# Merging the first experts' sums, a layer norm and the query/key/value projections into one phase

## Chip, cores and metric

One core of one Trainium2 chip. The metric is device time in microseconds (us); the time before is the median of 3 runs.

## What is computed

Two transformer layers on x of 4 batches x 512 tokens x 256 features, float32. Each layer is x = x + attention(layernorm(x)), then x = x + experts(layernorm(x)). The part around the change is the end of the first layer and the start of the second:

```python
out = jnp.einsum('nec,ne->nc', y, w_tok)      # first experts: 2 of 8 per token, weighted sum
x = x + out
x = x + _L1_attn_ref(_layernorm(x, axis=-1), L1_attn_w_qkv, L1_attn_w_out)
# in _L1_attn_ref
qkv = x @ w_qkv                               # 256 -> 3 * 256
qkv = qkv.reshape(b, s, 3, HEADS, HEAD_DIM)   # 16 heads of 16
q, k, v = (qkv[:, :, 0], qkv[:, :, 1], qkv[:, :, 2])
```

## The kernel before

x stays in SBUF (all_x, 16 tiles of 128 tokens, 4 tiles to a batch). The work is a row of phases. Each phase is a Block: every engine gets its own instruction list, waits on semaphores inside it, and all engines meet at its end before the next phase starts. The order on an engine is the order in which the code issues; nothing reorders it. The phases around the change, in order:

1. **experts_phase** (L1178) for the first layer. 40 slot tiles of 128 token rows are gathered from DRAM by POOL (L921), run through up and down matmuls, and each result tile is put by POOL to choice_outs in DRAM at its token's place (L1233). SP waits until all puts have landed (L1249), then loads the two chosen experts' rows of each batch into l0me_picked (8 DMAs, L1253). DVE adds them, weighted, to all_x: 8 instructions to a batch, 32 in all (L1378).
2. **layernorm_phase** "ln2" (L137). For each batch: DVE statistics (4 BN_STATS L180, 4 aggregates L184, one add L188), ACT square root (L224), DVE scales (reciprocal L194, offset L197), ACT normalize (4 instructions, L232), PE turns the result by 8 transposes into 2 of 4 PSUM banks (L261), ACT copies the high part (2 instructions, L239), DVE subtracts the low part (2 instructions, L203). SP loads w_qkv and w_out at the start of this phase (L1403, L1408).
3. **project1_phase** (L1434). ACT and DVE split w_qkv into a high and a low part (L1500, L1501, L1522, L1524). PE then projects batch by batch (L1474): values by 24 matmuls, then four query/key chunks of 128 features by 6 matmuls each (L1484). Every product is three matmuls of high and low parts (L49 to L51). Each of the 16 query/key chunks is cut into three bf16 parts: first (ACT, L1514), rest (DVE, L1534), second (ACT, L1497), third (DVE, L1528), and SP stores it to qk_parts in DRAM, 384 KB (L1459). There are four places for parts; chunk n waits for the landing of store n - 4. Second and third of chunk n are issued only after first and rest of chunk n + 1. POOL waits for first of chunk 5 (L1468) and then issues the first stack load: 16 DMAs of 128 KB from qk_parts to l_qs and l_ks (L1428).
4. **attention1_phase** (L1540) starts when all 16 stores have landed.

The lines that gate PE in the projection:

```python
pe.wait_ge(w_split, 2)                            # L1473, once
if b: pe.wait_ge(values_read, 2 * b + j - 1)      # L1477
if b: pe.wait_ge(rest_ready, 4 * (b - 1) + j + 1) # L1486
```

The second layer's experts use the same experts_phase with out_dram given; there SP also stores the output.

Of the kernel before, what the change touches and what calls it, by code (L numbers as in the profile page):

```python
# [5 lines left out]

# [7 lines left out]
F32R = mybir.dt.float32r  # L14
# [122 lines left out]
def layernorm_phase(nc, tag, signals, call, x_sb, ident, xnT, rows_dram=None, loads=None, x_loaded=None):  # L137

    with ExitStack() as ctx:
        m = Memory(nc, ctx, tag)
        stats = m.sb("stats", [P, TILES, 6])
        moments = m.sb("moments", [P, TILES, 2])
        std = m.sb("std", [P, TILES])
        rstd = m.sb("rstd", [P, TILES])
        offset = m.sb("offset", [P, TILES])
        places = 2 if rows_dram is None else BATCH
        xn = m.sb("xn", [P, places, BT, DM])  # L150
        rows_stored = m.sem("rows_stored") if rows_dram is not None else None
        turned = [m.ps(f"turned{i}") for i in range(4)]

        chain, var_ready, std_ready, scale_ready, xn_ready, turned_ready, high_ready, low_ready = signals
        chained, batches, turns = call * LN_CHAIN, call * BATCH, call * DK * BATCH
        block = ctx.enter_context(nc.Block())

        @block.sync
        def _(sp):
            if loads:  # L160
                loads(sp)
            if rows_dram is not None:
                for b in range(BATCH):
                    sp.wait_ge(xn_ready, batches + b + 1)
                    sp.dma_start(rows_dram[b * SEQ:(b + 1) * SEQ, :].rearrange("(t p) d -> p t d", p=P),
                                 xn[:, b % places, :, :]).then_inc(rows_stored, 16)
            if rows_dram is not None:
                sp.wait_ge(rows_stored, 16 * BATCH)

        @block.vector  # L170
        def _(dve):
            count = [chained]

            def statistics(b):

                tiles = range(b * BT, (b + 1) * BT)
                if x_loaded:
                    dve.wait_ge(x_loaded[b], 16)
                for t in tiles:
                    dve.bn_stats(stats[:, t, :], x_sb[:, t, :]).then_inc(chain, 1)  # L180
                for t in tiles:
                    count[0] += 1
                    dve.wait_ge(chain, count[0])
                    dve.bn_aggr(moments[:, t, :], stats[:, t, :]).then_inc(chain, 1)  # L184
                count[0] += BT
                dve.wait_ge(chain, count[0])
                cols = slice(b * BT, (b + 1) * BT)
                dve.tensor_scalar(std[:, cols], moments[:, cols, 1], LN_EPS, None, ALU.add).then_inc(var_ready, 1)  # L188

            def scales(b):  # L190

                cols = slice(b * BT, (b + 1) * BT)
                dve.wait_ge(std_ready, batches + b + 1)
                dve.reciprocal(rstd[:, cols], std[:, cols]).then_inc(chain, 1)  # L194
                count[0] += 1
                dve.wait_ge(chain, count[0])
                dve.scalar_tensor_tensor(offset[:, cols], moments[:, cols, 0], -1.0, rstd[:, cols], ALU.mult,  # L197
                                         ALU.mult).then_inc(scale_ready, 1)

            def low_parts(b):  # L200
                for k in range(DK):
                    dve.wait_ge(high_ready, turns + DK * b + k + 1)
                    dve.tensor_tensor(xnT[1][:, k, b * SEQ:(b + 1) * SEQ], turned[(DK * b + k) % 4][:, :],  # L203
                                      f32(xnT[0][:, k, b * SEQ:(b + 1) * SEQ]),
                                      ALU.subtract).then_inc(low_ready, 1)
# [3 lines left out]
            scales(0)  # L209
            statistics(2)  # L210
            scales(1)
            statistics(3)
            scales(2)
            low_parts(0)
            scales(3)
            for b in range(1, BATCH):
                low_parts(b)

        @block.scalar
        def _(act):  # L220
            def root(b):
                cols = slice(b * BT, (b + 1) * BT)
                act.wait_ge(var_ready, batches + b + 1)
                act.activation(std[:, cols], std[:, cols], ACT.Sqrt).then_inc(std_ready, 1)  # L224

            def normalize(b):
                act.wait_ge(scale_ready, batches + b + 1)
                if b >= places:
                    act.wait_ge(turned_ready, turns + DK * (b - places + 1))
                for t in range(BT):  # L230
                    i = b * BT + t
                    last = act.activation(xn[:, b % places, t, :], x_sb[:, i, :], ACT.Identity, bias=offset[:, i:i + 1],  # L232
                                          scale=rstd[:, i:i + 1])
                last.then_inc(xn_ready, 1)

            def high_parts(b):
                for n in range(DK * b, DK * (b + 1)):
                    act.wait_ge(turned_ready, turns + n + 1)
                    act.copy(xnT[0][:, n % DK, b * SEQ:(b + 1) * SEQ], turned[n % 4][:, :]).then_inc(high_ready, 1)  # L239

            root(0)
            root(1)
            normalize(0)
            root(2)
            normalize(1)
            root(3)
            normalize(2)
            high_parts(0)
            normalize(3)
            for b in range(1, BATCH):  # L250
                high_parts(b)

        @block.tensor
        def _(pe):
            for n in range(DK * BATCH):
                b, k = divmod(n, DK)
                pe.wait_ge(xn_ready, batches + b + 1)
                if n >= 4:
                    pe.wait_ge(low_ready, turns + n - 3)
                for t in range(BT):  # L260
                    last = pe.transpose(turned[n % 4][:, t * P:(t + 1) * P],  # L261
                                        xn[:, b % places, t, k * P:(k + 1) * P], ident[:, :])
                last.then_inc(turned_ready, 1)
# [645 lines left out]
class Dispatch:  # L909


    def __init__(self, m, mix):
# [5 lines left out]
        self.loaded = [mix.own(f"rows_loaded{i}") for i in range(RING)]  # L918

# [258 lines left out]
def experts_phase(nc, mix, loads, up, up_split, down_high, to, rows_dram, outs_dram, ident, x_sb, out_dram=None):  # L1178
# [4 lines left out]
    with ExitStack() as ctx:  # L1183
        m = Memory(nc, ctx, mix.tag + "e")
        rows, loaded = to.rows, to.loaded
        picked_cols = BATCH * 2 * BT * DM
        if mix.experts * DK * UP >= picked_cols:
            picked = f32(loads.up[:, :, :, :]).rearrange("p e k n -> p (e k n)")[:, 0:picked_cols]
        else:
            picked = m.sb("picked", [P, picked_cols])[:, :]  # L1190
        picked = picked.rearrange("p (b j t d) -> p b j t d", b=BATCH, j=2, t=BT)
# [7 lines left out]
        stored = [mix.own(f"stored{i}") for i in range(RING)]  # L1199
# [47 lines left out]
        def _(sp):  # L1247
            for i in range(RING):
                sp.wait_ge(stored[i], 16 * STEPS)  # L1249
            for b in range(BATCH):  # L1250
                for j in range(2):
# [711 lines left out]
```

## Time and profile before

| | |
|---|---|
| median of 3 runs | 1560.69 us (1559.98 to 1562.33) |
| profiled execution, its own time | 1559.74 us |
| span of its profile | 1558.0 us |
| mean granted TensorE clock | 0.918 of full |
| PE busy | 1263.6 us (81%), 8658 instructions |
| DVE busy | 1048.4 us (67%), 2721 instructions |
| ACT busy | 882.9 us (57%), 2306 instructions |
| POOL busy | 561.6 us (36%), 814 instructions |

The page gives busy times of each engine over the whole span; PE is TensorE's matmuls, PEld its weight loads, which overlap them. The time of a run is some 1.7 us above the span of the profile. Times in the views below count from the start of the span.

### The profile page before, as it was taken

The numbers are of one execution on the slowest core, as the hardware profiler recorded it, in microseconds if no ns is written. First come the engines' busy times: TensorE is split into PE (matmuls) and PEld (weight loads), VectorE is DVE, ScalarE is ACT, GpSimd is POOL, SyncE is SP. The second block draws the span as 40 slices with busy tenths as digits, with TensorE's granted clock in tenths as the row PEclk, the third lists the DMA queues.
The fourth block names the chain that finished last, engine by engine and source line by source line (L and its number), as shares of the span: only waits on it lengthen the run. The fifth ranks groups of instructions, "written<-read, shape, count | busy, mean of one in ns | idle before, by whom it ended". The sixth has DMA issues, their size and how long they took to land. (4 is left out here: it accounts for less than half of the span.)

```text
span 1558.0 us, 28759 instructions
## 1 busy us (share of the span) xinstructions
PE 1263.6 (81%) x8658; PEld 1104.9 (71%) x8659; DVE 1048.4 (67%) x2721; ACT 882.9 (57%) x2306; POOL 561.6 (36%) x814
## 2 busy tenths in 40 slices
PE   4799999999999999999528863868888886518993
PEld 3798989899998989998416752747666765307882
DVE  6576767767676767777565436578888886595444
ACT  5455656556565656555525544577777785435551
POOL 4122322323132322322026750264545552055772
PEclk9899999999999999999758995979999999558996
DMA  4000000000000000000232343655544400822335
GB/s 132 1 21 1 21 2 20 0 20 0 0 20 0 20 0 20 0 1 1 75 101 75 101 134 89 196 88 67 65 63 63 54 0 1 257 37 72 102 103 192
DMA packets 73275, 86.39 MB, mean 55 GB/s; under 512 B 6992, under 2 KB 65792, under 8 KB 73216
## 3 DMA queue, kind: packets, MB, share of 16 engines
q1 hardware_dynamic: 64000, 60.49, 16.8%
q0 software_dynamic: 9216, 25.18, 5.2%
q8 instruction: 30, 0.49, 0.1%
q14 instruction: 29, 0.24, 0.0%
HBM read 61.52 MB, written 24.12 MB: 55 GB/s over the span
## 5 line engine op out<-in xcount | busy, mean ns | idle before, releaser
L452 POOL TENSOR_TENSOR l0a_probs<-l0a_probs,a_inverse 128x128 f32<-128x128 f32 x64 | 25.7, 402 | 512.8 <-DVE a_inverse L759 512.8
L661 ACT ACTIVATE l0a_probs<-a_score,a_shift 128x128 f32<-128x128 f32 (+3 forms) x256 | 134.2, 527 | 70.1 <-DVE a_shift L754 64.3
L1725 ACT ACTIVATE a_probs<-a_score,a_shift 128x128 f32<-128x128 f32 (+3 forms) x256 | 134.7, 535 | 26.3 <-DVE a_shift L1797 25.2
L1814 DVE TENSOR_TENSOR a_pT_lo<-a_turn,a_pT_hi 128x384 fp32r<-128x384 f32 (+1 forms) x192 | 113.7, 594 | 46.0 <-ACT a_pT_hi L1736 46.0
L749 DVE CUSTOM_DVE_ANT_0 a_score<-a_score,l0c_causal_row 128x128 f32<-128x128 f32 (+3 forms) x256 | 123.3, 502 | 4.2 <-PE a_score L51 1.6
L767 DVE TENSOR_TENSOR a_pT_lo<-a_turn,a_pT_hi 128x384 fp32r<-128x384 f32 (+1 forms) x192 | 114.8, 599 | 13.7 <-ACT a_pT_hi L671 12.1
L671 ACT CAST a_pT_hi<-a_turn 128x384 fp32r<-128x384 f32 (+1 forms) x192 | 97.3, 511 | 42.1 <-PE a_turn L542 41.2
L1736 ACT CAST a_pT_hi<-a_turn 128x384 fp32r<-128x384 f32 (+1 forms) x192 | 93.4, 530 | 37.2 <-PE a_turn L1641 37.2
L1797 DVE TENSOR_REDUCE a_shift<-a_score 128x1 f32<-128x128 f32 (+3 forms) x256 | 111.6, 477 | 4.3 <-PE a_score L1633 4.3
L1607 POOL TENSOR_SCALAR a_probs<-a_probs,a_inverse 128x256 f32<-128x256 f32 (+2 forms) x192 | 110.2, 592 | 0.0
L454 POOL TENSOR_SCALAR l0a_probs<-l0a_probs,a_inverse 128x256 f32<-128x256 f32 (+2 forms) x192 | 109.8, 590 | 0.0
L1641 PE MATMUL a_turn<-all_ident,a_probs 128*128 128x128 f32 x640 | 103.9, 278 | 5.8 <-POOL a_probs L1607 5.0
L542 PE MATMUL a_turn<-l0c_to_order,l0a_probs 128*128 128x128 f32 x640 | 101.9, 274 | 5.9 <-POOL l0a_probs L454 5.9
L1632 PE MATMUL a_score<-l_ks,l_qs 128*128 (+4 forms) x256 | 72.8, 312 | 34.8 <-ACT a_probs L1725 24.9
L722 DVE SCALAR_TENSOR_TENSOR a_qT_lo<-a_proj,a_bias_all,a_qT_hi 128x256 fp32r<-128x256 f32 x128 | 56.0, 479 | 60.8 <-ACT a_qT_hi L645 60.8
L49 PE MATMUL a_score<-a_kT_hi,a_qT_hi 128*128 128x128 f32 (+3 forms) x256 | 93.8, 366 | 1.8 <-DVE a_qT_lo L722 1.8
L542 PEld LDWEIGHTS a_turn<-l0c_to_order,l0a_probs 128*128 128x128 f32 x640 | 79.2, 140 | 21.7 <-POOL l0a_probs L454 6.7
L645 ACT ACTIVATE a_qT_hi<-a_proj,a_bias_all 128x256 fp32r<-128x256 f32 x128 | 53.8, 472 | 69.3 <-PE a_proj L51 69.3
L1649 PE MATMUL a_out<-a_pT_hi,a_both_parts 128*128 128x512 f32 (+3 forms) x256 | 80.0, 323 | 9.5 <-DVE a_oT_lo L1803 9.1
L49 PE MATMUL a_proj<-a_wv_hi,l_xnT_hi 128*128 128x256 f32 x256 | 78.1, 305 | 7.4 <-DVE a_kT_lo L722 6.8
L261 PE MATMUL ln_turned<-all_ident,ln_xn 128*128 128x128 f32 x128 | 31.3, 425 | 64.9 <-ACT ln_xn L232 49.9
L49 PE MATMUL a_out<-a_pT_hi,a_v_hi 128*128 128x512 f32 (+3 forms) x256 | 80.3, 314 | 4.3 <-DVE a_pT_lo L767 4.2
(369 smaller groups left out, 4602.7 us busy)
## 6 DMA issues: line engine op xcount, KB each, us to landing
l_qs<-qk_parts SPq DMA_DIRECT2D x56, 128.0 KB, 4.5
l_ks<-qk_parts SPq DMA_DIRECT2D x56, 128.0 KB, 8.1
qk_parts<-p_parts SPq DMA_DIRECT2D x16, 384.0 KB, 2.7
l1f_up_lo<-in_L_ffn_w_dram SPq DMA_DIRECT2D x4, 1408.0 KB, 12.3
token_rows<-ln_xn SPq DMA_DIRECT2D x8, 512.0 KB, 2.8
l0me_picked<-choice_outs SPq DMA_DIRECT2D x8, 512.0 KB, 7.4
l1f_up_lo<-choice_outs SPq DMA_DIRECT2D x8, 512.0 KB, 7.4
all_x<-in_L_attn_x_dram SPq DMA_DIRECT2D x4, 512.0 KB, 5.7
```

The lines of the kernel that those rows point to most:

```text
L49: pe.matmul(out, sh, mh, start=start, stop=False)
L454: last = pool.tensor_scalar(rows, rows, by, 1.0, ALU.mult, ALU.mult)
L542: last = pe.transpose(turn_bank[group % 2][:, col:col + P], probs[u % 2][:, TRI[i] + k * P:TRI[i] + (k + 1) * P], to_order[:, :])
L661: last = act.activation(probs[u % 2][:, TRI[i]:TRI[i] + (i + 1) * P], score_bank[bank][:, col:col + (i + 1) * P], ACT.Exp, bias=shift[:, u ...
L671: act.copy(pT[0][:, at:at + width], turn_bank[group % 2][:, 0:width]).then_inc(turn_high, 1)
L749: last = dve.tensor_tensor_reduce(out=rows, in0=rows, in1=causal_row[:, SEQ - (i + 1) * P:], scale=1.0, scalar=LOWEST, op0=ALU.add, op1=AL ...
L767: dve.tensor_tensor(pT[1][:, at:at + width], turn_bank[group % 2][:, 0:width], f32(pT[0][:, at:at + width]), ALU.subtract).then_inc(turn_r ...
L1607: last = pool.tensor_scalar(rows, rows, by, 1.0, ALU.mult, ALU.mult)
L1641: last = pe.transpose(turn_bank[group][:, col:col + P], probs[v % 4][:, TRI[i] + k * P:TRI[i] + (k + 1) * P], ident[:, :])
L1725: last = act.activation(probs[u % 4][:, TRI[i]:TRI[i] + (i + 1) * P], score_bank[bank][:, col:col + (i + 1) * P], ACT.Exp, bias=shift[:, u ...
L1797: last = dve.reduce_max(shift[:, u % 4, c:c + 1], score_bank[bank][:, col:col + (i + 1) * P], AX.X, negate=True)
L1814: dve.tensor_tensor(pT[v % 2][1][:, at:at + width], turn_bank[group][:, 0:width], f32(pT[v % 2][0][:, at:at + width]), ALU.subtract).then_ ...
```

## The change

The first experts' sums, the layer norm "ln2" and the projections become one phase, join_phase, which takes the place of the end of experts_phase, of the third layernorm_phase and of project1_phase. The layer norm's steps become methods of a class LayerNorm (statistics, scales, low_parts on DVE; root, normalize, high_parts on ACT; turn on PE); the other layer norms call them in the order they had. In join_phase the layer norm has 2 PSUM banks instead of 4, beside the 6 of the projections. Core of the diff:

```diff
-def project1_phase(nc, loads, stacks, xnT, parts_dram, values):
+def join_phase(nc, mix, up, to, outs_dram, x_sb, ident, ln_signals, call, loads, stacks, xnT, parts_dram, values):
...
+        picked = rows_picked(up)
+        norm = LayerNorm(m, ln_signals, call, x_sb, ident, xnT, [m.ps(f"turned{i}") for i in range(DK)], 2)
...
         @block.sync
         def _(sp):
+            for i in range(RING):
+                sp.wait_ge(to.stored[i], 16 * (mix.slot_tiles // RING))
+            for b in range(BATCH):
+                load_picked(sp, picked, outs_dram, b, picked_loaded[b])
...
         @block.gpsimd
         def _(pool):
-            pool.wait_ge(first, 6)
+            pool.wait_ge(stored[0], 16)
+            pool.wait_ge(stored[1], 16)
             stacks.load(pool, 0, stacks.first_loaded)
...
         @block.tensor
         def _(pe):
-            pe.wait_ge(w_split, 2)
-            for b in range(BATCH):
+            def project(b):
+                pe.wait_ge(norm.low_ready, norm.turns + DK * (b + 1))
...
+            norm.turn(pe, 0)
+            norm.turn(pe, 1)
+            pe.wait_ge(w_split, 2)
+            project(0)
+            norm.turn(pe, 2)
+            project(1)
+            norm.turn(pe, 3)
+            project(2)
+            project(3)
...
         @block.scalar
+            act.wait_ge(raw_loaded, 16)
+            act.activation(w[0][:, :, 0:DM], raw[:, :, 0:DM], ACT.Identity, scale=SCALE1).then_inc(w_high, 1)
+            act.copy(w[0][:, :, DM:], raw[:, :, DM:]).then_inc(w_high, 1)
+            norm.root(act, 0)
+            norm.normalize(act, 0)
+            norm.root(act, 1)
+            norm.high_parts(act, 0)
+            norm.normalize(act, 1)
+            norm.root(act, 2)
+            norm.high_parts(act, 1)
+            values_of(0)
+            norm.normalize(act, 2)
+            norm.root(act, 3)
+            parts_of(0)
+            norm.high_parts(act, 2)
+            norm.normalize(act, 3)
+            values_of(1)
+            parts_of(1)
+            norm.high_parts(act, 3)
+            for b in (2, 3):
+                values_of(b)
+                parts_of(b)
...
         @block.vector
             dve.wait_ge(w_high, 2)
...
+            sums(0)
+            statistics(0)
+            sums(1)
+            norm.scales(dve, 0)
+            statistics(1)
+            sums(2)
+            norm.scales(dve, 1)
+            norm.low_parts(dve, 0)
+            statistics(2)
+            sums(3)
+            norm.scales(dve, 2)
+            norm.low_parts(dve, 1)
+            statistics(3)
+            norm.scales(dve, 3)
+            parts_of(0)
+            norm.low_parts(dve, 2)
+            parts_of(1)
+            norm.low_parts(dve, 3)
+            parts_of(2)
+            parts_of(3)
```

sums(b) is the loop of L1372 to L1379 for one batch. values_of(b) and parts_of(b) hold the instructions of the old loops for one batch. picked has four places of one batch each in the up-projection weights of the first experts (two in the high, two in the low part), which the experts no longer need; before it was a tile of its own. In experts_phase:

```diff
         @block.sync
         def _(sp):
-            for i in range(RING):
-                sp.wait_ge(stored[i], 16 * STEPS)
-            for b in range(BATCH):
...
+            if next_loads:
+                next_loads(sp)
             if out_dram is not None:
+                for i in range(RING):
+                    sp.wait_ge(stored[i], 16 * STEPS)
```

next_loads issues the loads of w_qkv (one DMA) and w_out (8 DMAs) as the first thing SP does in the first layer's experts phase. In the second layer's experts phase the loads, sums and stores stay as they were.

## Rows read from the trace of the kernel before

**Rows 1.** Stretches: PE, PEld, DVE, ACT, POOL busy us (instructions), PEclk, DMA share, GB/s.
```profile
952.00:966.00 14.00, 7.81 (x32) 6.27 (x32) 7.91 (x26) 11.01 (x25) 0.00 (x0) 0.50 0.05 8
...
969.40:975.00 5.60, 5.60 (x25) 5.60 (x26) 0.00 (x0) 0.74 (x3) 0.00 (x0) 0.50 0.00 0
...
980.00:1006.00 26.00, 25.31 (x145) 21.74 (x144) 12.67 (x20) 13.83 (x32) 8.50 (x16) 1.00 0.82 232
1006.00:1017.00 11.00, 1.16 (x7) 0.66 (x6) 5.68 (x9) 5.21 (x10) 0.00 (x0) 0.65 0.64 215
```

**Rows 2.** Timeline: start us, us, engine, line, operation [idle before]: last put to first statistics.
```profile
925.00 0.97 POOL L1233 DMA_INDIRECT choice_outs<-l0me_outs,l0f_put_at  x1 [0.30 <-issue]
927.50 6.97 SPq L1253 DMA_DIRECT2D l0me_picked<-choice_outs  x8
932.97 13.25 DVE L1378 SCALAR_TENSOR_TENSOR all_x<-l0me_picked,l0f_share,all_x 128x256 f32<-128x256 f32 x32 [10.05 <-DMA l0me_picked<-choice_outs]
946.50 0.37 SPq L1403 DMA_DIRECT2D l_w_qkv<-in_L_attn_w_qkv_dram  x1
...
946.54 1.40 DVE L180 BATCH_NORM_STATS2 ln_stats<-all_x 128x6 f32<-128x256 f32 x4 [0.33 <-PEq L1183]
```

**Rows 3.** Timeline of the second layer norm's phase, single steps of a batch.
```profile
948.34 1.40 DVE L180 BATCH_NORM_STATS2 ln_stats<-all_x 128x6 f32<-128x256 f32 x4
...
950.13 0.17 DVE L194 RECIPROCAL ln_rstd<-ln_std 128x4 f32<-128x4 f32 x1
...
950.41 1.40 DVE L180 BATCH_NORM_STATS2 ln_stats<-all_x 128x6 f32<-128x256 f32 x4
...
952.61 2.08 ACT L232 ACTIVATE ln_xn<-all_x,ln_offset,ln_rstd 128x256 f32<-128x256 f32 x4
...
952.66 4.04 PE L261 MATMUL ln_turned<-all_ident,ln_xn 128*128 128x128 f32 x16 [28.64 <-ACT ln_xn L232]
```

**Rows 4.** Timeline: split of the qkv weights, first projection.
```profile
965.90 0.63 ACT L1500 ACTIVATE p_w_hi<-l_w_qkv 128x512 fp32r<-128x512 f32 x1 [1.02 <-PEq L142]
...
968.11 1.22 DVE L1524 TENSOR_TENSOR p_w_lo<-l_w_qkv,p_w_hi 128x1024 fp32r<-128x1024 f32 x1
...
969.38 0.58 PE L49 MATMUL p_bank<-p_w_hi,l_xnT_hi 128*128 128x256 f32 x1 [5.12 <-DVE p_w_lo L1524]
```

**Rows 5.** Timeline of PE's weight loads: first of batch 1, first of batch 2.
```profile
980.10 0.19 PEld L49 LDWEIGHTS p_bank<-p_w_hi,l_xnT_hi 128*128 128x128 f32 x1
...
988.44 0.19 PEld L49 LDWEIGHTS p_bank<-p_w_hi,l_xnT_hi 128*128 128x128 f32 x1
```

**Rows 6.** Timeline: PE's last projection, ACT's last first part, start of the attention phase.
```profile
1006.40 0.39 PE L51 MATMUL p_bank<-l_xnT_hi,p_w_lo 128*128 128x512 f32 x1
...
1010.47 0.59 ACT L1514 CAST p_parts<-p_bank 128x512 bf16<-128x512 f32 x1 [1.08 <-DMA qk_parts<-p_parts]
...
1016.60 1.04 ACT L1762 CAST a_w_hi<-l_w_out 128x1024 fp32r<-128x1024 f32 x1 [4.17 <-PEq L1437]
```

**Rows 7.** Tile qk_parts: the stack loads issued by POOL (ns min/median/max), and who waited.
```profile
L1428 POOL DMA_DIRECT2D l_qs<-qk_parts x8: 537/546/622, 987.0 to 990.8; - x8
...
  ACT p_parts L1514: 10.2, 7
```

**Rows 8.** DMA issues, 979 to 988 us: KB each, median us to landing.
```profile
qk_parts<-p_parts SPq DMA_DIRECT2D x4, 384.0 KB, 2.7
```

**Rows 9.** DMA, 988 to 1006 us: queues (packets, MB, share of 16 engines), issues.
```profile
q0 software_dynamic: 768, 2.10, 48.7%
q1 hardware_dynamic: 2679, 2.63, 48.2%
...
qk_parts<-p_parts SPq DMA_DIRECT2D x7, 384.0 KB, 6.1
```

**Rows 10.** Timeline of POOL: last gather of the routing phase, first work of the next.
```profile
815.50 0.95 POOL L921 DMA_INDIRECT l0f_rows<-token_rows,l0f_gather_at  x1 [0.31 <-issue]
819.02 0.56 POOL L1237 MEMSET l0me_h<- 128x256 f32 x2 [2.57 <-POOLq L929]
```

More of the change, by code:

```diff
@@ L190, in scales @@
[L190 to L205, printed above, removed]
+                norm.statistics(dve, b)
@@ L219, in _ @@
         @block.scalar
         def _(act):
[L221 to L249, printed above, removed]
+            norm.root(act, 0)
@@ L250, in _ @@
+            norm.root(act, 1)
[6 more added lines that the diff above has]
+            norm.normalize(act, 3)
             for b in range(1, BATCH):
-                high_parts(b)
+                norm.high_parts(act, b)
         @block.tensor
         def _(pe):
[L255 to L263, printed above, removed]
+            for b in range(BATCH):
+                norm.turn(pe, b)
@@ L918, in __init__ @@
         self.loaded = [mix.own(f"rows_loaded{i}") for i in range(RING)]
+        self.stored = [mix.own(f"stored{i}") for i in range(RING)]
     def gather(self, pool, s, rows_dram):
@@ L1185, in experts_phase @@
         rows, loaded = to.rows, to.loaded
[L1186 to L1191, printed above, removed]
+        picked = rows_picked((loads.up,)) if out_dram is not None else None
         xT = [m.pair(f"xT{i}", [P, DK * P]) for i in range(2)]
@@ L1454, in _ @@
         def _(sp):
+            for i in range(RING):
+                sp.wait_ge(to.stored[i], 16 * (mix.slot_tiles // RING))
+            for b in range(BATCH):
+                load_picked(sp, picked, outs_dram, b, picked_loaded[b])
             for n in range(4 * BATCH):
@@ L1508, in _, with second_part, parts_of @@
                     last.then_inc(values_read, 1)
+            def second_part(n):
+                act.wait_ge(rest_ready, n + 1)
+                act.copy(parts[:, n % 4, 1, :], rest[:, n % 3, :]).then_inc(second, 1)
+            def parts_of(b):
                 for j in range(4):
@@ L1520, in _, with third_part, parts_of, sums @@
         def _(dve):
+            def third_part(n):
+                dve.wait_ge(second, n + 1)
+                dve.tensor_tensor(parts[:, n % 4, 2, :], rest[:, n % 3, :], parts[:, n % 4, 1, :], ALU.subtract).then_inc(third, 1)
+            def parts_of(b):
+                for n in range(4 * b, 4 * b + 4):
+                    dve.wait_ge(first, n + 1)
+                    if n >= 3:
+                        dve.wait_ge(third, n - 2)
+                    dve.tensor_tensor(rest[:, n % 3, :], bank[2 + n % 4][:, :], parts[:, n % 4, 0, :], ALU.subtract).then_inc(rest_ready, 1)
+                    if n:
+                        third_part(n - 1)
+            def sums(b):
+                dve.wait_ge(picked_loaded[b], 16 * 2)
+                add_picked(dve, x_sb, picked, to.share, b, added)
+            def statistics(b):
+                dve.wait_ge(added, BT * (2 * b + 2))
+                norm.statistics(dve, b)
             dve.wait_ge(w_high, 2)
```

201 lines of the change are left out of this document (125 added, 76 removed).

## Prediction

> **What bounds the kernel now.** I read the stretches first. Between the last put of the first experts and the second attention TensorE's work is thin: from 952 to 966 us PE is busy 7.81 of 14.00 us at half clock, and from 1006 to 1017 us 1.16 of 11.00 [rows 1]. The reader is to see that three things stand one behind the other there. The timeline shows them. The last put is issued at 925.00, SP issues the first loads of the picked rows at 927.50, DVE waits until 932.97 and then runs all 32 sums in 13.25 us, alone; the first statistics start at 946.54 [rows 2]. Then the layer norm of all four batches runs, then ACT and DVE split the qkv weights (965.90 to 968.11 + 1.22), and only at 969.38 does PE project the first batch [rows 4]. From there PE is the bound: 25.31 busy of 26.00 us from 980 to 1006 [rows 1]. At the end ACT makes the last first part at 1010.47 after a wait for a store, and the attention starts at 1016.60 [rows 6]. So the stretch from 932.97 to 1016.60, 83.6 us, is a chain: sums, layer norm, split, projections, tail. Everything later starts from its end, and the change leaves everything later alone.
>
> **The chain after the change, step by step.**
>
> *Start.* Before, SP waits for the puts inside the experts phase and issues at 927.50, some 1.5 us after POOL's last issue is over (925.00 + 0.97) [rows 2]. Now a phase end lies between. Its price after a POOL DMA is not shown at this place. Bound below: 0.33 us, the restart of DVE at 946.54 [rows 2]; 925.97 + 0.33 comes before 927.50, so it would cost nothing. Bound above: POOL's 2.57 us between the routing phase's last gather and its next work [rows 10]; 925.97 + 2.57 = 928.5, which is 1.0 late. I take 1.0, since the row is the same engine after the same kind of instruction. First sum: 932.97 + 1.0 = 934.0.
>
> *Weights.* The load itself was never late: issued at 946.50, used at 965.90 [rows 2, 4]. Issuing it earlier gains nothing by itself; it lets the split run early. The split takes 965.90 to 969.33, some 3.4 us with its hand-over [rows 4], and now lies between about 928.5 and 932, in DVE's wait for the picked rows. Its cover is 2 us long beyond that; without the cover it would cost up to 3.4. The nine loads that SP now issues at the start of the experts phase have nothing behind them on SP. They share the DMA engines with two early gathers: the first four were issued before the phase, and the last of them at 815.50 [rows 10], so I cost them at nothing, at most 1 us.
>
> *DVE until the first projection.* One batch of sums is 13.25 / 4 = 3.3 us [rows 2]. One batch of statistics is 948.34 - 946.54 = 1.8 us [rows 2, 3]. Scales are 950.41 - 950.13 = 0.3 us. ACT's normalize of a batch takes 2.08 us and PE's eight transposes half of 4.04, or 2.0 [rows 3]. PE's list has turn(0), turn(1), project(0), so the path is sums(0), statistics(0), sums(1), scales(0), statistics(1), sums(2), scales(1), normalize(1), turn(1): 3 x 3.3 + 2 x 1.8 + 2 x 0.3 + 2.1 + 2.0 = 18.2 us. Project(0) starts at 934.0 + 18.2 = 952.2 instead of 969.38: 17.2 us earlier. Batch 0's normalize, turn, high and low parts fit beside sums(2) and just after; they are ready by 949.5.
>
> *PE.* Project(0) took 980.10 - 969.38 = 10.7 us, its first 5.60 at half clock; a later batch takes 988.44 - 980.10 = 8.3 [rows 1, 4, 5]. Two turns now stand between projections; at full clock I take half of 2.0, 1.0 each. ACT's chain for turn(2) is values_of(0), then normalize(2), done near 960.5, before PE is free at 962.9; so PE does not wait. Sum: 10.7 + 1.0 + 8.3 + 1.0 + 8.3 + 8.3 = 37.6, end of PE near 989.9.
>
> *Tail.* From the last first part to the attention it is 1016.60 - 1010.47 = 6.1 us (second, third, last store, phase end) [rows 6]. With no wait ahead of it that part starts 0.3 after PE's end, so the attention starts at 989.9 + 0.3 + 6.1 = 996.3.
>
> *Stores and stack load.* Before, stores that landed in 2.7 us while alone [rows 8] took a median of 6.1 us beside the stack load [rows 9], and ACT waited 10.2 us for them, in 7 places [rows 7]. The stack load of 2.10 MB takes 48.7% of 18 us, that is 8.8 us of all 16 engines, and 2.63 MB of stores 8.7 us [rows 9]; the 16 stores of 384 KB, 6.3 MB, come to some 21 us, so the whole demand is about 30 us. The stack load is moved from chunk 5's first part to the landing of stores 0 and 1: near 967.2, when chunk 3 and the next batch's stores are still 3.5 us away. It so gets a head start of 3.5 us instead of 1. The first store is issued near 963; 963 + 30 = 993, about when the last store is due. DMA is then the second bound, close under PE. The wait that remains falls on chunk 7 (behind store 3, which by the list comes only after chunk 4's rest) and on chunks 9 to 11, on an ACT that was busy 13.83 of 26.00 us [rows 1] and so can catch up. Behind chunk 7's wait high_parts(3) is queued; project(3) needs it only at 981.5. So between 0 (all absorbed) and the old size (next section) I take 0.7 us. Attention start 997.0.
>
> A rule of the skill speaks against this overlap. The rows show POOL's stack loads issued in 537 to 622 ns each while DVE worked on parts [rows 7]. The Trainium skill ("SBUF — State Buffer", SBUF: two separate sides) says that a DVE instruction with two inputs in SBUF, or in certain fast modes, can hold POOL's port, and that DMAs issued by POOL then starve. By it the issues would stretch now that DVE has low parts and sums in the same phase; the trace shows a spread of 85 ns an issue, 16 x 0.085 = 1.4 us at most, and the stack load is not waited for before the attention.
>
> *The sum.* 1016.6 - 997.0 = 19.6 us less. The profiled execution took 1559.74 us (span 1558.0); 1559.74 - 19.6 = 1540.1. The median of the runs stands 0.95 above it, so 1541.1 us.
>
> **Rivals.**
>
> 1. *The DMA waits come along whole.* For it: demand and window are nearly equal, and each store was stretched from 2.7 to 6.1 us [rows 8, 9]. Against it: the stack load's longer head start, and two turns that spread the stores. Price: the old tail from PE's end (1006.40 + 0.39) to 1016.6 was 9.8 us [rows 6] instead of 6.4, and the old projections took 1006.8 - 969.4 = 37.4 us instead of 10.7 + 3 x 8.3 = 35.7. Together 5.1 us: attention at 1001.4, a gain of 15.2, 1545.5 us. The Trainium skill ("DMA: Bandwidth & Descriptors", Issuing engines are not separate DMA queues) has DMAs of all issuing engines share the same 16 DMA engines, which is what this rival needs; the trace agrees, with the shares 48.7% and 48.2% side by side [rows 9].
> 2. *More comes back.* The phase end hides (1.0), no store is waited for (0.7), and the clock is already up when project(0) begins, as the turns of batch 1 run right ahead of it: half of the first 5.60 us [rows 1], 2.8. Gain 19.6 + 4.5 = 24.1, 1536.6 us. Against: from 952 to 966 us PE turned 32 tiles in 7.81 busy us and stayed at 0.50 [rows 1].
> 3. *TensorE's clock stays at 1.2 GHz through the projections: slower.* PE's work is cut by waits on four other lists, and if the gaps keep the clock down, a batch costs 2 x 8.3 = 16.7 us. 4 x 16.7 + 2 x 2.0 = 70.8 from 952.2, end 1023.0, attention at 1029.4, 12.8 later than now: 1573.5 us. It decides against the change once some 39 us of projection beyond the first 5.6 run at 1.2 GHz. Against it: the projection rose to 1.00 in the old phase and kept it through ACT's store waits [rows 1], and its order of matmuls is the same. The Trainium skill ("TensorE: Matmul & The Clock Gate", What's actually happening) says that the low clock is the default, that activity releases it, and that it comes back after idling; that is what such gaps would do.
> 4. *The overlap doesn't come.* An in-order list holds another up: DVE's parts_of(0) behind scales(3), which waits for ACT's root(3) behind values_of(0). If PE had to wait for each such hand-over, the batches would run one after the other and the time would be that of before, 1560.7. Against it: beside three batches of projections DVE was busy 12.67 and ACT 13.83 of 26.00 us [rows 1], so the layer norm's steps of a batch, some 4 us on each, find room.
>
> **How the numbers follow.** My forecast has 0.68, rival 1 has 0.21, rival 2 has 0.06, rival 3 has 0.02 and rival 4 has 0.03. The time is that of the likeliest, 1541.1 us. The forecast's own bounds are the phase end (-1.0 to 0), the waits (-0.7 to +5), and the loads (+1). To hold 8 in 10 the range goes to rival 1 and a little beyond on the slow side and two thirds of the way to rival 2 on the fast side: 1537.8 to 1546.5. A measurement of this kernel can tell about 0.2%, 3.1 us, from no change. Faster by more: the forecast and rivals 1 and 2, 0.95. Within: rival 4, 0.03. Slower: rival 3, 0.02.
>
> **What the changed profile would show.** First sum at 933 to 934 (start); split of the weights ended before it; sums in four groups with statistics between; project(0) near 952, 18.2 us after the first sum; PE's projections in some 38 us with no gap over 1 us between them; stack load issued near 967; ACT's waits for stores well under 10.2 us in total; attention 6.4 us behind PE's end, near 997. The forecast is wrong if project(0) starts after 955 (the list order costs more than I see), if a gap over 2 us stands ahead of project(1), (2) or (3), if the granted clock falls below 1.00 after the first batch, or if the phases after the attention's start are not as long as before.

## The result, and the profile after

The changed kernel took 1546.24 us (median of 4 runs, 1544.60 to 1549.57) against 1560.43 us of the kernel before on the same chip: ratio 0.9912, 95% interval 0.9895 to 0.9929, or 13.7 us less (11.1 to 16.4). The same kernel measured once more (below) gave 1545.12 us, ratio 0.9904 (0.9887 to 0.9921). The forecast was 19.6 us less, 1541.1 us. The median of 1546.24 us lies at the very end of the forecast's range (1537.8 to 1546.5 us); the ratio, applied to the 1560.69 us that the forecast started from, gives 1547.0 us, just outside it. So the direction is right and the size is not: some 30% of the expected gain did not come.

The profile shown is that of the slowest of the four runs, 1549.57 us (span 1547.8). I read it from one mark, the end of the last put that POOL issues for the first experts (928.71 us here, 925.97 before), because the code ahead of that mark hardly changed and its time differs by chance from execution to execution (last experiment). From this mark to the attention's first matmul the kernel before took 90.7 us, the forecast said 71.0, and the profile has 78.75. The missing 7.7 us lie in two places.

**The first place is the phase end.** The timeline of the changed kernel, last put to first statistics:

```profile
927.74 0.97 POOL L1263 DMA_INDIRECT choice_outs<-l0me_outs,l0f_put_at  x1 [0.31 <-issue]
935.24 0.63 ACT L1561 ACTIVATE p_w_hi<-l_w_qkv 128x512 fp32r<-128x512 f32 x1 [8.02 <-PEq L1218]
935.34 2.03 SPq L1200 DMA_DIRECT2D l0f_up_hi<-choice_outs  x4
937.45 1.22 DVE L1610 TENSOR_TENSOR p_w_lo<-l_w_qkv,p_w_hi 128x1024 fp32r<-128x1024 f32 x1
940.75 3.38 DVE L1209 SCALAR_TENSOR_TENSOR all_x<-l0f_up_hi,l0f_share,all_x 128x256 f32<-128x256 f32 x8 [2.08 <-DMA l0f_up_hi<-choice_outs]
944.17 1.40 DVE L157 BATCH_NORM_STATS2 p_stats<-all_x 128x6 f32<-128x256 f32 x4
```

Before, SP's first picked load came 1.53 us behind the put [rows 2]; now it comes 6.63 us behind it. (SPq is SP's issuing of DMAs; a q behind an engine's name stands for its instruction queue.) All engines start together at 935.2, and the question is what ended last before that. The view of the phase's own line lists each engine's DRAIN (its last instruction in a phase) with minimum, median and maximum ns and first and last start; the first row is of the changed kernel:

```profile
L1218 SPq DRAIN  x2: 7/64/122, 826.3 to 1547.6; - x2
L1218 PEldq DRAIN  x2: 653/748/842, 926.2 to 1521.7; - x2
L1218 POOLq DRAIN  x2: 7717/8246/8776, 927.3 to 1523.0; - x2
```

POOL's first DRAIN starts at 927.3 and must be the short one, 7.72 us (8.78 would end after the others had restarted): it ends at 935.0, 6.27 us behind the last put's end, and the others restart 0.2 us later. The kernel before has the same row:

```profile
L1183 POOLq DRAIN  x2: 7772/8302/8831, 924.5 to 1533.1; - x2
```

924.5 + 7.77 = 932.2, just ahead of the first sum at 932.97 [rows 2]. The drain was there already, side by side with the picked loads, and cost nothing. The change put the two in series. The split of the weights ended at 938.67, 2.08 us before the first picked rows were there, so that it did stay hidden.

**The second place is the stores.** Project(0) starts 18.02 us after the first sum (forecast 18.2), but from there to TensorE's end it is 40.7 us (37.6), and from there to the attention 8.0. The DMA view of the changed kernel over 974 to 995 us, and the waits of ScalarE and of PE in the timeline:

```profile
q0 software_dynamic: 768, 2.10, 52.7%
q1 hardware_dynamic: 2393, 2.35, 39.8%
...
qk_parts<-p_parts SPq DMA_DIRECT2D x6, 384.0 KB, 7.7
```

```profile
980.62 0.58 ACT L1556 CAST p_parts<-p_bank 128x512 bf16<-128x512 f32 x1 [3.14 <-DMA qk_parts<-p_parts]
...
989.86 0.58 ACT L1556 CAST p_parts<-p_bank 128x512 bf16<-128x512 f32 x1 [4.59 <-DMA qk_parts<-p_parts]
...
993.53 0.58 ACT L1556 CAST p_parts<-p_bank 128x512 bf16<-128x512 f32 x1 [2.57 <-DMA qk_parts<-p_parts]
```

```profile
994.89 0.50 PE L50 MATMUL p_bank<-l_xnT_hi,p_w_hi 128*128 128x512 f32 x1 [2.00 <-DVE p_rest L1595]
...
996.38 0.63 PE L51 MATMUL p_bank<-l_xnT_lo,p_w_hi 128*128 128x512 f32 x1
...
999.10 0.40 PE L52 MATMUL p_bank<-l_xnT_hi,p_w_lo 128*128 128x512 f32 x1
1007.46 0.27 PE L1726 MATMUL a_score<-l_ks,l_qs 128*128 128x128 bf16 x1 [7.96 <-PEq L1462]
```

The stack load and six stores share the interval: together 92.5% of all 16 engines' time. A store takes a median of 7.7 us; alone it took 2.7 [rows 8]. Three of ScalarE's waits for a store that holds one of the four places for parts are shown; DVE waits for ScalarE, and PE waits 2.00 us for DVE's rest. PE's granted clock then fell to 0.50 of full, which is 1.2 of 2.4 GHz, from 996 to 998 us, and the matmul over 512 columns takes 0.63 us instead of 0.40. In all ScalarE waited for stores (us, times):

```profile
  ACT p_parts L1556: 11.6, 5
```

That is as long as before (10.2 us in 7 [rows 7]), although the kernel is now built so that it has other work to do.

### The profile page after: what moved, and what is told of

The parts are those of the page before. It is cut to its first block and busy times, and to the rows that moved or that the text cites. A ratio compares the mean times of both kernels' runs of the same rounds, so it can differ in the third digit from the quotient of the medians.

```text
span 1547.8 us, 28755 instructions
## 1 busy us (share of the span) xinstructions
PE 1264.3 (82%) x8658; PEld 1106.9 (72%) x8659; DVE 1047.6 (68%) x2721; ACT 881.5 (57%) x2306; POOL 559.7 (36%) x814
## 5 line engine op out<-in xcount | busy, mean ns | idle before, releaser
L655 ACT ACTIVATE a_qT_hi<-a_proj,a_bias_all 128x256 fp32r<-128x256 f32 x128 | 53.7, 471 | 69.3 <-PE a_proj L52 69.3
L1743 PE MATMUL a_out<-a_pT_hi,a_both_parts 128*128 128x512 f32 (+3 forms) x256 | 80.5, 325 | 9.5 <-DVE a_oT_lo L1897 9.1
L51 PE MATMUL a_score<-a_kT_lo,a_qT_hi 128*128 128x128 f32 (+3 forms) x256 | 83.1, 325 | 0.0
```

The lines of the kernel that those rows point to most:

```text
L51: pe.matmul(out, sh, ml, start=False, stop=False)
```

## The experiments

All times in this table are from the profiled execution of each kernel, in us: from the last put's end to the first sum, from there to project(0) (P(0) in the table), to PE's end and to the attention, and the sum of the four; then the median time of the runs and the ratio to the kernel before measured beside it (1558.98 to 1560.84 us), with its 95% interval.

| kernel | to sum | to P(0) | to PE end | to att. | sum | runs | ratio |
|---|---|---|---|---|---|---|---|
| before | 7.00 | 36.41 | 37.41 | 9.84 | 90.7 | 1560.43 | |
| forecast | 8.0 | 18.2 | 37.6 | 7.2 | 71.0 | 1541.1 | |
| changed | 12.04 | 18.02 | 40.73 | 7.96 | 78.8 | 1546.24 | 0.9912 |
| e12_after_again | 12.69 | 18.01 | 40.74 | 9.01 | 80.4 | 1545.12 | 0.9904 (0.9887 to 0.9921) |
| e1_boundary | 12.09 | 36.42 | 37.11 | 9.65 | 95.3 | 1564.92 | 1.0024 (1.0012 to 1.0036) |
| e5_pool_pad | 17.27 | 18.02 | 39.22 | 10.75 | 85.3 | 1557.87 (one run) | |
| e2_picks_early | 12.04 | 18.01 | 39.67 | 10.78 | 80.5 | 1548.17 | 0.9906 (0.9881 to 0.9931) |
| e3_split_early | 9.96 | 18.01 | 38.56 | 9.73 | 76.3 | 1544.17 | 0.9892 (0.9874 to 0.9911) |
| e10_two_split | 6.94 | 18.02 | 39.19 | 9.52 | 73.7 | 1540.02 | 0.9895 (0.9866 to 0.9924) |
| e6_weights_late | 17.14 | 18.02 | 37.43 | 8.59 | 81.2 | 1550.16 | 0.9940 (0.9918 to 0.9961) |
| e4_parts8 | 12.56 | 18.02 | 36.31 | 6.95 | 73.8 | 1541.43 | 0.9876 (0.9857 to 0.9895) |
| e8_stack_last | 12.72 | 18.02 | 36.31 | 25.76 | 92.8 | 1560.61 | 1.0007 (0.9994 to 1.0021) |
| e7_old_trigger | 12.64 | 18.02 | 37.65 | 9.76 | 78.1 | 1547.04 | 0.9928 (0.9911 to 0.9946) |
| e9_all | 6.92 | 18.03 | 36.88 | 7.50 | 69.3 | 1537.74 | 0.9853 (0.9832 to 0.9874) |

### The phase end

**e1_boundary** puts only a phase end into the kernel before: the picked loads and the sums move, unchanged, into a phase of their own.

```
@@ SP, from the end of experts_phase into sums_phase
             for i in range(RING):
                 sp.wait_ge(to.stored[i], 16 * (mix.slot_tiles // RING))
             for b in range(BATCH):
...
@@ behind the call of experts_phase
+            sums_phase(nc, mix, to, outs_dram, x_sb)
```

> Kernel before, with one phase end put between the last put of the first experts and the loads of the picked rows. Theory (POOL's drain at a phase end): POOL leaves the phase 6.3 us after its last put, so the picked loads are issued some 6.6 us after it instead of 1.5: +5.1 us, 1565.5 us. Rival (the price of my prediction, 1.0): 1561.4 us. Second rival (the late start belongs to the long instruction lists of the joined phase): no change, 1560.4 us, and the loads issued within 2 us.

The first load came 6.64 us behind the put (before 1.53), 5.1 us later; the runs took 3.7 us more (1.9 to 5.6). So the phase end alone has this price at its place, without anything else of the change.

**e5_pool_pad** asks what the drain waits for. It puts ten memsets on POOL behind the last put (PAD is 10).

```
             put(SLOTS - 1)
+            if out_dram is None:
+                for i in range(PAD):
+                    pool.memset(pad[:, i, :], 0.0)
```

> The changed kernel with ten memsets of 128x512 f32 on POOL (of a tile nobody reads) behind the second layer's last put, ahead of the phase end. In the changed kernel POOL's DRAIN at that phase end finished 6.27 us after the last put's end. Theory A, the drain waits until the descriptors of the last put are done with (elapsed time): it still finishes about 6.3 us after the put's end as long as the memsets take less, so put to first picked load stays 6.6 us. Theory B, the drain does work of its own of about 6 us: it finishes the memsets' sum (some 3 to 6 us) later than before, put to first picked load 10 to 12.5 us, and the kernel 3 to 6 us slower. The first layer's experts phase runs none of them.

The edit puts the memsets into the first layer's experts phase, ahead of the changed phases, and not into the second's, as the expectation has it; the gathers near 807 to 812 us that other expectations call the second layer's are the first experts' too. The memsets and the drain in its profile:

```profile
927.36 4.74 POOL L1279 MEMSET l0me_pad<- 128x512 f32 x10
```

```profile
L1219 POOLq DRAIN  x2: 8834/10664/12494, 925.9 to 1530.8; - x2
```

Here the first of the two drains is the long one, as ScalarE restarts at 938.63: 925.9 + 12.49 = 938.4, which is 6.27 us behind the memsets' end at 932.10, as it was 6.27 us behind the put's end without them. Put to first load is 11.37 us, 4.74 more. So it is not time that runs from the last put, nor from its landing (theory A falls); the drain has 6.27 us of its own, behind the memsets as behind the put (theory B). The total of 1557.87 us is a single run and 11.6 us above the changed kernel, more than the 3 to 6 expected; its profile has 6.5 us of that up to the attention, and the rest isn't explained. What the drain does in its 6.27 us isn't shown; on the DMA queues nothing moved between 930 and 935 us in the changed kernel.

**e2_picks_early** issues all picked loads in the experts phase again, so that they run beside the drain; all else is the changed kernel.

```
@@ experts_phase, SP
+            for i in range(RING):
+                sp.wait_ge(stored[i], 16 * STEPS)
+            for b in range(BATCH):
+                load_picked(sp, picked, outs_dram, b, picked_loaded[b])
             if out_dram is not None:
@@ join_phase, SP
-            for i in range(RING):
-                sp.wait_ge(to.stored[i], 16 * (mix.slot_tiles // RING))
-            for b in range(BATCH):
-                load_picked(sp, picked, outs_dram, b, picked_loaded[b])
```

> Changed kernel, with the loads of the picked rows issued by SP inside the experts phase, as before the change. Theory: they land beside POOL's drain; the sums then start behind the phase entry and the split of the weights, some 3.5 us after the entry instead of 5.5: -2.1 us, 1544.1 us. Rival (the loads themselves are late, not the phase end): the first sum comes 5 us sooner, 1541 us. Rival (the start is not on the chain): no change.

It gained nothing, where 2.1 us were expected, and the timeline shows why:

```profile
927.53 2.03 SPq L1200 DMA_DIRECT2D l0f_up_hi<-choice_outs  x4
929.60 4.66 SPq L1200 DMA_DIRECT2D l0f_up_lo<-choice_outs  x4
934.69 0.63 ACT L1557 ACTIVATE p_w_hi<-l_w_qkv 128x512 fp32r<-128x512 f32 x1 [10.19 <-PEq L1218]
...
936.89 1.22 DVE L1606 TENSOR_TENSOR p_w_lo<-l_w_qkv,p_w_hi 128x1024 fp32r<-128x1024 f32 x1
938.03 3.37 DVE L1209 SCALAR_TENSOR_TENSOR all_x<-l0f_up_hi,l0f_share,all_x 128x256 f32<-128x256 f32 x8
```

The picked rows were there early, but two other things came into their place. SP issued the last four of its eight loads in 4.66 us, until 934.26, later than POOL's drain (932.26), so that SP held the phase end. And the split of the weights, 934.69 to 938.03, had lost its cover and stood ahead of the first sum. The sum came 12.04 us behind the put, by coincidence the changed kernel's very number.

**e3_split_early** also moves the split of the weights to the end of the experts phase, and **e10_two_split** beside that issues only batches 0 and 1 of the picked loads early:

```
@@ e3 and e10: experts_phase, ACT, then DVE
             run(act, tile_step)
+            if after:
+                after.split_high(act)
...
             run(dve, tile_step)
+            if after:
+                after.split_low(dve)
@@ e10 alone: experts_phase, SP
-            for b in range(BATCH):
+            for b in range(BATCH if out_dram is not None else 2):
                 load_picked(sp, picked, outs_dram, b, picked_loaded[b])
@@ e10 alone: join_phase, SP
+            for b in range(2, BATCH):
+                load_picked(sp, picked, outs_dram, b, picked_loaded[b])
```

> As the run with early picked loads, and the split of the qkv weights done by ACT and DVE at the end of the experts phase. Theory: the first sum starts within 0.3 us of the phase entry, 5.4 us sooner than in the changed kernel: 1540.8 us. Rival (ACT's and DVE's added work lengthens the experts phase): 1544 us or more.

> The changed kernel with the picked loads of two batches and the split of the weights in the experts phase, and the four places for the parts as they are. If the start and the store waits are separate terms: first sum 6.9 us behind the last put as with all edits (12.0 in the changed kernel), 18.0 us to the first projection, and from there 46 to 50 us to the attention as in the other kernels with four places; total 5 us under the changed kernel, about 1541. If an earlier start is given back by the DMAs' load (the picked loads of batches 2 and 3 meet the stores), 2 us of it come back: 1543.

With e3 the sum came right behind the phase's start, as expected, but 9.96 us behind the put, 2.1 us sooner than in the changed kernel and not 5.4. The phase's start was held by SP's issue alone (its loads ended at 934.9, all engines restarted at 935.3, the drain had ended at 931.65). With e10 it came at 6.94 us, 5.1 us earlier than in the changed kernel, and the total is 1540.02 us. So the start takes apart into three pieces that lie side by side behind the put: the drain (6.3 us), SP's issue of eight loads (6.7 us in e2, 8.0 in e3) and the split (3.4 us). Each counts only once the others are out of the way.

**e6_weights_late** tests the early load of the weights by itself: the same kernel, but the load at the head of the joint phase.

```
@@ join_phase, SP
+            loads.start(sp, w_qkv, w_out)
             for i in range(RING):
@@ the call of experts_phase
-                              next_loads=lambda sp: next_loads.start(sp, w_qkv, w_out))
```

> The changed kernel, but the loads of the projections' weights are issued at the head of the joint phase, ahead of the picked loads, in place of the first layer-norm's side of the experts phase. If the early load is worth what stood on the way of the split: 1.3 MB at about 350 GB/s go first, 4 to 5 us, and the first sum comes 4 to 6 us later than in the changed kernel (10 to 11 us after SP's first issue, 5.4 there), total +4 to +6 us. If the weights' load was hidden anyway: within 1 us. If the early load had cost time upstream (gathers, rows and weights of the experts): the first gather of the second layer comes earlier than 812.6 us by some 2.8 us, and the total gains that.

The first picked load came 10.84 us behind the put, the first sum 17.14 (12.04), and the time is 3.9 us above the changed kernel's. So this order is some 4 us dearer. ScalarE now waits for the weights, but the sum waits for the picked rows:

```profile
ACT p_w_hi L1562 <- DMA l_w_qkv<-in_L_attn_w_qkv_dram: 13.2, 1, 13.2
...
DVE all_x L1209 <- DMA l0f_up_hi<-choice_outs: 2.0, 1, 2.0
```

The split of the weights ended at 938.17, 2.0 us before the first sum at 940.16. What came late is the picked load, as SP issued the nine loads of weights ahead of it in 4.2 us (929.53 to 933.69). The price is that of this order at the head of the phase; the weights issued behind the picked loads were not tried.

### The stores and the stack load

**e4_parts8** gives the parts of queries and keys eight places in place of four (the layer norm's buffer goes into the tile of the experts' down weights, which are free).

```
-        parts = m.sb("parts", [P, 4, 3, SEQ], BF16)
+        parts = m.sb("parts", [P, 8, 3, SEQ], BF16)
-                    if n >= 4:
-                        act.wait_ge(stored[n % 4], 16 * (n // 4))
+                    if n >= 8:
+                        act.wait_ge(stored[n % 8], 16 * (n // 8))
```

> Changed kernel with eight places for the bf16 parts instead of four (the normalized rows lie in the down weights of the first experts, which are free by then). Theory (ACT waits for places whose stores land late beside the stack load): ACT's 11.6 us of waits go to under 2, and 3.5 us of the time with them: 1542.7 us. Rival (the DMA engines themselves are the bound, places only move the wait): the last store lands when it did, 1546.2 us.

**e8_stack_last** leaves the four places and takes the stack load away from the stores instead.

```
@@ join_phase, POOL, ahead of the first stack load
-            pool.wait_ge(stored[0], 16)
-            pool.wait_ge(stored[1], 16)
+            for i in range(4):
+                pool.wait_ge(stored[i], 16 * BATCH)
```

> The changed kernel, but POOL issues the first stack load only once all 16 stores of the parts have landed, so that no store meets it. If the landing waits come from the stack load beside the stores: the stores land in under 3 us each again, ScalarE's waits for them fall from 11.6 us to under 3, the first projection to TensorE's end falls from 40.7 to about 37.6 us (the forecast's term), and TensorE's end to attention grows from 8.0 to some 12 us or more, since the load's issue (about 8 us here) now stands on the path: total about +2 to +6 us. If the four places alone make the waits, they stay at 10 us or more and the first projection to TensorE's end stays near 40 us: total +8 to +10 us.

The two repairs have nothing in common, yet both bring projections to PE's end to the same 36.31 us (40.7 in the changed kernel). In e4 the stores were as slow as ever and ScalarE waited for none; in e8 they were fast and it hardly waited (2.0 us in 3). The DMA views, e4 over 974 to 995 us and e8 over the same interval:

```profile
qk_parts<-p_parts SPq DMA_DIRECT2D x11, 384.0 KB, 7.8
```

```profile
qk_parts<-p_parts SPq DMA_DIRECT2D x11, 384.0 KB, 2.5
```

So it takes both, four places and a stack load beside the stores, to make PE wait; 4.4 us of PE's 40.7 are theirs. The time of e4 is 1541.43 us, 4.8 under the changed kernel.

e8 as a whole missed its expectation of +2 to +6 us by far: it took 1560.61 us, 14.4 above the changed kernel. I had counted the load's issue and forgotten what follows it, its landing and the drain (the second line has the median time from issue to landing, 8.7 us):

```profile
L1462 POOLq DRAIN  x1: 11329/11329/11329, 1007.7 to 1007.7; - x1
```

```profile
l_ks<-qk_parts POOLq DMA_DIRECT2D x8, 128.0 KB, 8.7
```

```profile
1007.77 1.05 POOL L1453 DMA_DIRECT2D l_ks<-qk_parts  x2
...
1019.27 0.27 PE L1726 MATMUL a_score<-l_ks,l_qs 128*128 128x128 bf16 x1 [25.76 <-PEq L1462]
```

POOL had issued the last stack load by 1008.8, and it landed at 1018.3; POOL's drain ends at 1019.0, 0.7 us behind that, and the attention, which needs the load, starts 0.3 later. So the 10.2 us from the last issue are the load's own time to land, but for 0.7. In the changed kernel the same drain ran 981.7 to 993.7, again 0.7 us behind the landing, far ahead of the end.

**e7_old_trigger** gives the stack load its old trigger.

```
-            pool.wait_ge(stored[0], 16)
-            pool.wait_ge(stored[1], 16)
+            pool.wait_ge(first, 6)
```

> The changed kernel, but the first stack load waits for chunk 5's first part again, as in the kernel before, in place of the landing of stores 0 and 1. If the head start that the forecast gave this trigger is worth something, its store waits grow: projections to attention 50 us or more (48.7 in the changed kernel), total +1 to +3 us. If the overlap alone counts: within 1 us of the changed kernel, 48 to 49 us. If a later load meets fewer stores: 46 to 47 us, total -2 us.

The load was issued 16.7 us behind project(0) instead of 15.7 and 15.0; projections to attention took 47.4 us instead of 48.7 and 49.7, while the time, 1547.04 us, was 1.9 us above the changed kernel's beside it, with intervals that overlap. The trigger moved by 1.0 to 1.7 us only, and within that no gain of the head start shows.

### All together, and the changed kernel again

**e9_all** is e10 with e4's eight places.

> The changed kernel with three edits together: the picked loads of the first two batches are issued in the experts phase, behind its last put (the other two at the head of the joint phase, so that SP's issue of eight loads, 6.7 us and more with the picks all early, does not hold the phase end); the weights are split into high and low parts at the end of the experts phase; and the parts of queries and keys have eight places for four. Theory: the phase end is then bounded by POOL's DRAIN alone (6.3 us after the last put), the first two batches have landed by then, and the first sum comes about 7.0 us behind the put (12.0 in the changed kernel); eight places give another 4.9 us as alone. Put to attention 68.9 us (78.8 in the changed kernel, 90.7 before), total about 1536.5 us. Rival: sums that start earlier run into late loads of batches 2 and 3 and give back up to 2 us (1538.5); or SP's issue still holds the phase end (first sum 9.5 us behind the put, 1539).

```profile
924.92 2.03 SPq L1200 DMA_DIRECT2D l0f_up_hi<-choice_outs  x4
929.89 2.90 SPq L1200 DMA_DIRECT2D l0f_up_lo<-choice_outs  x4
930.31 3.38 DVE L1209 SCALAR_TENSOR_TENSOR all_x<-l0f_up_hi,l0f_share,all_x 128x256 f32<-128x256 f32 x8 [5.14 <-DMA l0f_up_hi<-choice_outs]
```

The second group of loads waits for the phase end (POOL's drain ended at 929.65), the first has landed when the phase begins, and the sum starts 0.66 us behind the drain. Put to attention took 69.3 us, 1.7 less than the forecast for the change itself; the time is 1537.74 us, 22.9 less than before (19.7 to 26.2), and beats both kernels. The two repairs add up: 5.1 us at the start and 4.3 behind project(0), 9.4 together, against the changed kernel's profile; its medians differ by 8.5.

**e12_after_again** is the changed kernel itself.

> The changed kernel itself, once more and with five rounds. Its first profile had the second layer's first gather at 812.6 us, against 809.8 before; other kernels with the same code ahead of it had 807 to 812. If this is chance of the execution: the gather comes elsewhere in 807 to 812 this time, last put to attention stays at 78.8 +- 1 us, and the ratio to the kernel before stays at 0.990 to 0.993. If the early loads of the weights cost the experts phase: again near 812.5.

The gather came at 806.9 us (812.6 in the first profile), the last put ended at 922.95 (928.71). The other kernels had put ends from 923.0 to 927.4, early weights or late. So the 2.7 us by which the first profile of the changed kernel came late at the last put can't be put down to the change. PE's clock is one place where the two profiles part; the stretch from 720 to 740 us, first profile, then this one (the granted clock is the third number from the end):

```profile
720.00:740.00 20.00, 18.30 (x124) 17.07 (x122) 14.33 (x44) 10.42 (x28) 4.17 (x8) 0.91 0.00 1
```

```profile
720.00:740.00 20.00, 18.30 (x139) 17.14 (x138) 14.86 (x45) 11.95 (x33) 4.53 (x9) 1.00 0.00 1
```

Put to attention was 80.4 us instead of 78.8, a little outside the expected 1 us, all of it in the first landing and the tail.

## Why the prediction was right or wrong

- **Start: wrong, by 4.0 us.** The step that failed is the upper bound of the phase end's price "after a POOL DMA": I took 1.0 us from POOL's pause behind the last gather [rows 10], "since the row is the same engine after the same kind of instruction". A pause of 2.57 us behind a gather was no bound for the end behind the puts: there it is 6.3 + 0.3 us before SP's first issue. POOL had issued 4 indirect DMAs in the one phase and 76 in the other (last section). The row that gives the price was in the trace of before, hidden beside the picked loads: put end + 6.27 + 0.36 + 5.47 (before's load to first sum) = 938.1 us against the forecast's 934.0, and 12.04 us behind the put is what came.
- **Weights: right that the split lies in DVE's wait for the picked rows** (it ended 2.08 us ahead of them; my margin was 2). "Issuing it earlier gains nothing by itself" isn't settled: in e6 the late load cost 3.9 us, but by SP's issue ahead of the picked rows and not by the split. The load's cost upstream, taken as 0 to 1 us, didn't show.
- **The path from the first sum to project(0): right.** 18.2 us forecast, 18.02 in every kernel with the new order.
- **PE: 37.6 us forecast, 40.7 measured.** Without waits it is 36.3 (e4, e8), so the term itself was 1.3 us too high. It lies in project(0): in e8 it began at 957.20 and turn(2) behind it at 966.43, 9.2 us for the 10.7 that I carried over. The granted clock explains it: over the first 12 us from project(0) on it was 0.93 in e8 (0.90 and 0.94 in the two profiles of the changed kernel) against 0.76 before (0.50 is 1.2 GHz, 1.00 is 2.4). So about half of what the 5.60 us at half clock had cost did not come along; rival 2 had 2.8 us for all of it.
- **Stores and stack load: wrong.** The demand was right (in e4, with all of it in 40 us, the shares 50.4% and 23.4% make 29.5 us of all engines; I had 30), and so was the time of issue (15.0 us behind project(0) forecast, 15.7 and 15.0 measured). The step that failed is the overlap, "an ACT that was busy 13.83 of 26.00 us and so can catch up", with 0.7 us for what remains. ScalarE waited 11.6 and 13.5 us; each wait hits the head of its in-order list, DVE's rest is behind it, and PE behind that. From project(0) to the attention it is 48.7 and 49.7 us against 44.8 forecast; rival 1, the waits coming along whole, had 49.2.
- **The sum.** +4.0 - 0.2 + 3.1 + 0.8 = 7.7 us, which is 78.75 - 71.0. So rival 1 is what happened, plus a start that no case of mine held. That rival 1's 1545.5 us lies close to the medians is luck: with the start it makes 1549.5. The runs were 3 to 4 us better than this account. The two profiles of the changed kernel show 10.2 and 11.9 us gained up to the attention and 1.0 and 1.4 behind it; where the rest is I can't say, and chance ahead of the last put is as large.
- **Signs.** Two of the forecast's signs of being wrong came: project(0) started at 958.8 (956.0 if counted from the put as before; the bound was 955), through the phase end and not through the list order, as the sign had it, and the clock fell below 1.00 after the first batch. From the attention's start to the end of the span it is 540.3 us, before 541.4.
- **Rival 3 fell** (clock 1.00 from 968 to 994 us, and 0.67 from 994 to 998, behind PE's 2 us wait), and rival 4 too. The Trainium skill ("SBUF — State Buffer", SBUF: two separate sides) lets DVE starve DMAs issued by POOL while it runs in a mode that takes two ports, and counts two SBUF inputs only against a POOL instruction that reads SBUF. No such effect showed here: the issues took 530 to 622 ns, as before (532 to 622). That DMAs of all issuing engines share the same 16 DMA engines (the Trainium skill, "DMA: Bandwidth & Descriptors", Issuing engines are not separate DMA queues) agrees with the runs: stores issued by SP took 2.5 us without POOL's stack load beside them, 7.7 with it.

## What to carry to other kernels

Before a phase end is put on the path, read every engine's DRAIN of that phase in the trace, and take the time by which it ends behind the engine's last work: a drain that is hidden today is the first thing to surface, and a similar row elsewhere is no substitute. When a cover is taken away, list all that lies under it (here the drain, SP's issue and the split), since removing the longest alone only shows the next. And idle time on an engine with an in-order list doesn't absorb a wait at the head of that list; places do.

## What was unexpected in the hardware's behaviour

POOL's DRAIN at a phase end can take a time of its own behind POOL's last instruction, and it differs by phase. Behind the last put of the first experts it ended 6.27 us later in all twelve profiles that end with a put (the kernel before, e1 and the ten of the changed order), and as much behind the memsets of e5. Behind the last put of the second experts it ended 7.58 us later in all thirteen. Behind an attention phase, in which POOL issues no DMA, it ended 0.1 us after POOL's last instruction. POOL issues 76 indirect DMAs in the first experts' phase and 92 in the second's, and 6.27 / 76 and 7.58 / 92 both make 0.082 us. That the drain grows with this number is my estimate from these two phases; no run varied it.

In two other phases the drain ended shortly behind the landing of POOL's last DMA. It ended 2.0 us behind the last of four gathers in the routing phase (drain 809.5 + 8.91, last gather's end 816.45), and in the profile of e12 that was 0.2 us behind the gather's landing. In the phase of the stack load it ended 7.5 to 11.0 us behind the last issue but 0.7 us behind the last landing, in every profile.

SP issues the first four picked loads in 2.0 us and the next four in 4.7 (e2) to 6.0 (the changed kernel), so an issue queue itself can be what ends a phase last.
